# Layer two's dense units at nine to four bodies with three buffers, and a reordered set-up, in a three-layer graph network kernel

**Profile.** One profiled execution on the slowest core, in us unless ns is written; L12 is line 12 of the kernel. 1 busy time (PEld: TensorE's weight loads), 2 busy tenths in 40 slices (PEclk: granted clock), 3 DMA queues, 4 the chain that ended last, 5 costly groups with the idle time before them and its releaser, 6 DMA issues. The chain is left out here.

```text
span 3867.7 us, 66240 instructions
## 1 busy us (share of the span) xinstructions
PE 3327.7 (86%) x19058; PEld 2233.9 (58%) x19058; DVE 1881.6 (49%) x5253; ACT 719.4 (19%) x1438; POOL 2584.6 (67%) x2650
## 2 busy tenths in 40 slices
PE   2257878776999979899999999999787999999996
PEld 2146763333555557766666666666776555555553
DVE  6677767776878745333333233233264333333333
ACT  1204557884000005200000000000003000000002
POOL 4476777665777740377667677677771777777777
PEclk8567556887999989889889898889589999999996
DMA  5514556677777761866566666555546998888864
GB/s 119 149 50 148 186 185 248 246 272 233 208 201 205 195 211 44 294 184 182 168 179 183 170 182 181 174 174 151 171 140 226 276 246 237 235 238 235 222 183 160
DMA packets 770132, 743.90 MB, mean 192 GB/s; under 512 B 57319, under 2 KB 689017, under 8 KB 764522
## 3 DMA queue, kind: packets, MB, share of 16 engines
q1 hardware_dynamic: 672216, 521.86, 45.0%
q0 software_dynamic: 92832, 219.11, 19.6%
q10 hardware_dynamic: 4978, 1.59, 0.2%
HBM read 568.91 MB, written 173.44 MB: 192 GB/s over the span
## 5 line engine op out<-in xcount | busy, mean ns | idle before, releaser
L825 POOL DMA_INDIRECT ring<-table,idx_now x2416 | 2378.5, 984 | 949.5 <-issue 699.6
L1477 DVE TENSOR_TENSOR big<-big,ps 128x32 f32 (+1 forms) x2416 | 484.2, 200 | 1622.6 <-PE ps L1073 1211.0
L1073 PE MATMUL ps<-onehot,ring 128*128 128x32 f32 x6592 | 925.4, 298 | 226.7 <-DMA ring<-table,idx_now 103.5
L1117 PE MATMUL ps<-area 128*128 128x512 f16 (+2 forms) x5018 | 1081.2, 373 | 0.3 <-ACT big L1000 0.3
L1073 PEld LDWEIGHTS ps<-onehot,ring 128*128 128x128 f32 x6592 | 910.6, 219 | 284.3 <-issue 232.9
L1117 PEld LDWEIGHTS ps<-area 128*128 128x128 bf16 x5018 | 524.2, 108 | 488.1 <-issue 114.5
L936 ACT ACTIVATE idx_now<-idx_all 128x5 int32 (+3 forms) x516 | 106.0, 207 | 2595.9 <-PE ps L1073 2578.2
L1089 PE MATMUL ps<-area 128*128 128x392 f16 (+2 forms) x1808 | 382.7, 372 | 122.9 <-ACT big L950 75.4
L950 ACT ACTIVATE big<-ps 128x784 f16<-128x784 f32 x544 | 420.0, 821 | 132.6 <-PE ps L1089 127.5
L1576 DVE TENSOR_TENSOR area<-ps,area 128x1024 f16<-128x1024 f16 x454 | 392.7, 920 | 42.0 <-PE ps L1089 39.8
L1089 PEld LDWEIGHTS ps<-area 128*128 128x128 f16 x1808 | 182.1, 135 | 298.7 <-ACT big L950 177.8
(11 more groups left out here) (154 smaller groups left out, 1936.2 us busy)
## 6 DMA issues: line engine op xcount, KB each, us to landing
edge_count<-big SPq DMA_DIRECT2D x34, 3136.0 KB
area<-edge_count SPq DMA_DIRECT2D x98, 1088.0 KB, 6.7
area<-edge_count SPq DMA_DIRECT2D x98, 640.0 KB, 5.2
big<-edge_count SPq DMA_DIRECT2D x32, 1280.0 KB
ring<-table,idx_now POOLq DMA_INDIRECT x2416
area<-table SPq DMA_DIRECT2D x98, 256.0 KB, 3.3
ring<-input SPq DMA_DIRECT2D x98, 256.0 KB, 2.7
input<-ring SPq DMA_DIRECT2D x48, 512.0 KB, 3.9
```

The costliest lines, as they stand in the source:

```text
L825: pool.indirect_dma_start(out=ring[:, g * n + j, 0:width], out_offset=None, in_=table[layer][:, :], in_offset=bass.IndirectOffsetOnAxis(ap ...
L1073: last = nc.tensor.matmul(to[:, m * W:(m + 1) * W], ring[:, k, m * P:(m + 1) * P], onehot[:, k, :], start=True, stop=True)
L1117: last = nc.tensor.matmul(dense_ps(layer, f, b_)[:, 0:wide].rearrange("p (h c) -> p h c", c=PAIR), plane[:, of:of + P], counts[:, at // PA ...
L1477: V.tensor_tensor(sums, sums, step, ALU.add).then_inc(s_acc[layer], 1)
```

**Timings so far.**

| what | value |
|---|---|
| time, median of 3 (lowest to highest) | 3867.7 us (3865.38 to 3869.25) |
| the profiled execution's own time | 3869.5 us |
| its span | 3867.7 us |
| PE busy | 3327.7 us (86%) |
| DVE busy | 1881.6 us (49%) |
| ACT busy | 719.4 us (19%) |
| POOL busy | 2584.6 us (67%) |
| mean granted clock of TensorE | 0.849 |

**Task.**

```python
h = relu(layernorm(x))
for Wl, bl, Wr, norm in layers:            # widths 128 -> 256 -> 256 -> 128
    agg = segment_sum(h[src], dst)         # sum over the edges of a node
    z = agg / max(degree, 1) @ Wl + bl + h @ Wr
    h = relu(batchnorm(z)) if norm else z  # no norm after the last layer
out = x + h
```

**Modification.** In layer two a turn holds four bodies with nine units in place of two bodies with five, and the units go round in three buffers in place of five. Layer three keeps its turns. In the set-up, the signal that the steps' bounds are turned into columns is given after the first 15 of the 45 small products, and the other two kinds are copied later; the statistics of the second group of blocks stand before the first steps' starts; the scales of a group stand before the clearing of sums that preceded them; and the normalised rows and their transposes are stored two chunks to a DMA, the transposes one pair behind (they were six chunks behind). The lines that only pass a layer on, and the sizes of semaphore lists, are left out here.

```diff
-TURN_PARTS = 2 * PARTS
-TURN_UNITS = 5
-UNIT_AT = (0, 1, 3, 4, 6)
+TURN_BODIES = (None, 4, 2)
+TURN_UNITS = (None, 9, 5)
+UNIT_AT = (None, (0, 1, 3, 5, 7, 8, 10, 12, 14), (0, 1, 3, 4, 6))
+UNIT_BUFFERS = (None, 3, 5)
...
+        def load_of(layer, t, k):
+
+            n = UNIT_BUFFERS[layer]
+            return k % n, t * (TURN_UNITS[layer] // n) + k // n
...
-            T_LAG = DEPTH - 2
...
-            def store_h0T(n, u):
-                sp.wait_ge(s_h0ev, n + 1)
-                sp.dma_start(input_dram[0][ds(n, 1)].rearrange("a p c -> p (a c)"), h0T_stage[:, u, :]).then_inc(s_slot[u], 16)
...
-                if not isinstance(n, int) or n >= T_LAG:
-                    store_h0T(n - T_LAG, (u - T_LAG) % DEPTH)
-            each_chunk(sp, store_h0)
+            T_LAG = 2
+            pairs = (CHUNKS + 1) // 2
+
+            def store_h0T(n, u, count):
+                sp.wait_ge(s_h0ev, n + count)
+                sp.dma_start(input_dram[0][ds(n, count)].rearrange("a p c -> p a c"), h0T_stage[:, u:u + count, :]).then_inc(s_slot[u // 2], 16)
+
+            def store_h0(n, u, t, count):
+                sp.wait_ge(s_h0, (n + count) * 2)
+                sp.dma_start(tb0[:, ds(n * 2, 2 * count), :],
+                             h0_stage[:, u:u + count, :].rearrange("p a (j f) -> p (a j) f", j=2)).then_inc(s_h0_out[u // 2], 16)
                 if not isinstance(n, int) or n >= T_LAG:
+                    store_h0T(n - T_LAG, (u - T_LAG) % DEPTH, 2)
+            each_pair(sp, store_h0)
...
-                            if UNIT_AT[k] == q:
-                                if not (isinstance(t, int) and t == 0):
-                                    sp.wait_ge(s_unit_used, u + (units_before(layer) + 1 - TURN_UNITS))
-                                load_unit(layer, k, unit, p, rows)
+                            if UNIT_AT[layer][k] == q:
+                                if not (isinstance(u, int) and u < UNIT_BUFFERS[layer]):
+                                    sp.wait_ge(s_unit_used, u + (units_before(layer) + 1 - UNIT_BUFFERS[layer]))
+                                load_unit(layer, load_of(layer, t, k)[0], unit, p, rows)
...
-            for k, row in enumerate((bound_row, away_row, grain_row)):
+            for k, row in ((0, bound_row), (1, away_row), (3, grain_row)):
                 for c in range(NCH):
-                    last = nc.tensor.matmul(ps[:, 0, k * NCH + c:k * NCH + c + 1], row[:, c * P:(c + 1) * P], ones[0:1, 0:1],
+                    last = nc.tensor.matmul(ps[:, k % 2, k * NCH + c:k * NCH + c + 1], row[:, c * P:(c + 1) * P], ones[0:1, 0:1],
                                             start=True, stop=True)
-            last.then_inc(s_stepT, 1)
+                if k != 1:
+                    last.then_inc(s_stepT, 1)
...
                 dve.wait_ge(s_stepT, 1)
-                link(V.tensor_copy(step_cols[:, :, :].rearrange("p k c -> p (k c)"), ps[:, 0, 0:3 * NCH]))
-                dve.sem_inc(s_steps_kept, 1)
+                link(V.tensor_copy(bounds, ps[:, 0, 0:NCH]))
                 dve.wait_ge(s_first_row, 16)
...
                 dve.sem_inc(s_step_made, 1)
+                dve.wait_ge(s_stepT, 2)
+                V.tensor_copy(away, ps[:, 1, NCH:2 * NCH])
+                link(V.tensor_copy(grains, ps[:, 1, 3 * NCH:4 * NCH]))
+                dve.sem_inc(s_steps_kept, 1)
...
+            norm_stats(1)
             starts_of_steps()
-            norm_stats(1)
...
                 if g:
+                    norm_scales(g)
                     clear(g - 1)
-                    norm_scales(g)
                 if 0 < g < GROUPS - 1:
                     norm_stats(g + 1)
```

More of the change, by code:

```diff
@@ L94 @@
 assert HBS % 4 == 0 and all((b - a) % 4 == 0 for a, b, _ in COUNT_LOOPS) and UNITS % FIRST_BUFFERS == 1 and 2 * UNIT_TURNS == W and TAIL > UNIT_TURNS
-TURN_PARTS = 2 * PARTS
-TURN_UNITS = 5
-UNIT_AT = (0, 1, 3, 4, 6)
+TURN_BODIES = (None, 4, 2)
+TURN_UNITS = (None, 9, 5)
+UNIT_AT = (None, (0, 1, 3, 5, 7, 8, 10, 12, 14), (0, 1, 3, 4, 6))
+UNIT_BUFFERS = (None, 3, 5)
 OWN_AT = (2, 5, 7)
 LAST_UNITS = PASSES * UNITS
-PASS_TURN = UNITS // TURN_UNITS
-END_TURN = LAST_UNITS // TURN_UNITS
+PASS_TURN, END_TURN = ([n and units // n for n in TURN_UNITS] for units in (UNITS, LAST_UNITS))
 OWN_TURN = CHUNKS // len(OWN_AT)
-assert all(b // 2 > END_TURN for b in BODIES[1:]) and OWN_TURN > PASS_TURN and OWN_TURN < END_TURN
-assert (LAST_UNITS - 1) % TURN_UNITS < TURN_UNITS - 1 and CHUNKS % len(OWN_AT) == 1
+assert all(BODIES[k] > END_TURN[k] * TURN_BODIES[k] and UNIT_BUFFERS[k] in (3, 5) for k in (1, 2)) and PASS_TURN[2] < OWN_TURN < END_TURN[2]
+assert all(n % b == 0 for n, b in zip(TURN_UNITS[1:], UNIT_BUFFERS[1:]))
+assert all((LAST_UNITS - 1) % n < n - 1 for n in TURN_UNITS[1:]) and CHUNKS % len(OWN_AT) == 1
 def gnn_kernel(nc, x, src, dst, Wl0, bl0, Wr0, g0, b0, Wl1, bl1, Wr1, g1, b1, Wl2, bl2, Wr2, out):
@@ L265, in gnn_kernel @@
         rest2 = [ring[:, PER_BODY[2] + b, :] for b in range(max(PER_BODY) - PER_BODY[2])] + [late_rest[:, :]]
-        assert len(rest2) == TURN_UNITS and HID == 2 * OUT_C
+        assert len(rest2) == UNIT_BUFFERS[2] and HID == 2 * OUT_C
         units_of = [[unit_parts(words, DENSE[0], IN_C) for words in first_buffers]]
@@ L270, in gnn_kernel @@
             words = nodes + (4 if layer == 1 else 2) * width
-            assert TURN_UNITS * words <= PADDED
-            units_of.append([unit_parts(area[:, b * words:(b + 1) * words], nodes, width, None if layer == 1 else rest2[b]) for b in range(TURN_UNITS)])
+            assert UNIT_BUFFERS[layer] * words <= PADDED
+            units_of.append([unit_parts(area[:, b * words:(b + 1) * words], nodes, width, None if layer == 1 else rest2[b]) for b in range(UNIT_BUFFERS[layer])])
         def upper(a):
@@ L334, in gnn_kernel @@
         s_h0ev = sem("s_h0ev")
-        s_h0_out = [sem(f"s_h0_out{u}") for u in range(DEPTH)]
+        s_h0_out = [sem(f"s_h0_out{w}") for w in range(DEPTH // 2)]
         s_slot = [sem(f"s_slot{u}") for u in range(DEPTH)]
@@ L358, in gnn_kernel @@
         s_count_out = [sem(f"s_count_out{b}") for b in range(2)]
-        s_unit_counts = [sem(f"s_unit_counts{b}") for b in range(TURN_UNITS)]
-        s_unit_rows = [sem(f"s_unit_rows{b}") for b in range(TURN_UNITS)]
+        s_unit_counts = [sem(f"s_unit_counts{b}") for b in range(max(UNIT_BUFFERS[1:]))]
+        s_unit_rows = [sem(f"s_unit_rows{b}") for b in range(max(UNIT_BUFFERS[1:]))]
         s_unit_split = sem("s_unit_split")
@@ L408, in loads_before @@
             first = sum(first_unit_at(turn, b) is not None for turn in range(TAIL)) if b < FIRST_BUFFERS else 0
-            return (0, first, first + uses(LAST_UNITS, b, TURN_UNITS))[layer]
+            return (0, first, first + (uses(LAST_UNITS, b, UNIT_BUFFERS[1]) if b < UNIT_BUFFERS[1] else 0))[layer]
         def first_unit_at(turn, g):
@@ L518, in dense_turns @@
         def dense_turns(eng, layer, turn):
+            each = TURN_UNITS[layer]
+            pass_turn, end_turn = PASS_TURN[layer], END_TURN[layer]
             def units(t):
-                if isinstance(t, int):
-                    return [(u, divmod(u, UNITS)[0], divmod(u, UNITS)[1]) for u in range(t * TURN_UNITS, min((t + 1) * TURN_UNITS, LAST_UNITS))]
-                return None
+                return [(u, divmod(u, UNITS)[0], divmod(u, UNITS)[1]) for u in range(t * each, min((t + 1) * each, LAST_UNITS))]
             def looped(t, p):
-                return [(t * TURN_UNITS + k, p, t * TURN_UNITS + (k - p * UNITS)) for k in range(TURN_UNITS)]
+                return [(t * each + k, p, t * each + (k - p * UNITS)) for k in range(each)]
             def chunks(t):
@@ L543, in dense_turns, with part_of @@
             alone(0)
[L544 to L549, removed]
+            loop(1, pass_turn, 0)
+            alone(pass_turn)
+            if layer == 1:
+                loop(pass_turn + 1, end_turn, 1)
+            else:
+                loop(pass_turn + 1, OWN_TURN, 1)
+                alone(OWN_TURN)
+                loop(OWN_TURN + 1, end_turn, 1, own=False)
+            for t in range(end_turn, -(-BODIES[layer] // TURN_BODIES[layer])):
                 alone(t)
         def parts_in(layer, t):
-            return PARTS if isinstance(t, int) and t * 2 + 1 == BODIES[layer] else TURN_PARTS
-        def part_of(t, q):
-            i = t * 2 + q // PARTS
+            n = TURN_BODIES[layer]
+            return PARTS * (min(n, BODIES[layer] - t * n) if isinstance(t, int) else n)
+        def part_of(layer, t, q):
+            i = t * TURN_BODIES[layer] + q // PARTS
             return i, q % PARTS, isinstance(i, int) and i
+        def load_of(layer, t, k):
+            n = UNIT_BUFFERS[layer]
+            return k % n, t * (TURN_UNITS[layer] // n) + k // n
         def step_runs():
@@ L601, in _ @@
             tb0 = table[0].rearrange("(b p) f -> p b f", p=P)
-            T_LAG = DEPTH - 2
-            def store_h0T(n, u):
```

(49 more changed lines are left out.)

**Predicted.** The prediction took TensorE to set layer two's pace while units last, then gathers alone, in two strictly successive stages whose gains add. It summed 46 - 10 + 28 = 64 us to 3,804 us, range 3,775 to 3,836.

**Effect.** New time over old: 0.9708, so faster.

The kernel takes 3753.8 us (median of 4 runs, 3749.6 to 3760.6), where the kernel before takes 3868.5 us beside it (3865.4 to 3876.3): a ratio of 0.9708, with a 95% interval of 0.969 to 0.9725. That is 114.7 us less. The profiled execution is the slowest of the four, 3760.6 us with a span of 3758.4 us, so its trace shows 109.3 us of the gain.

What follows compares the result with a forecast made beforehand.

Steps and rivals of the forecast that it cites:

- layer two's term: Layer two's gathers: a body loses a quarter of a unit, so 1,144 us where 1,190 stood, 46 us less.
- GpSimd as the floor: Layer two: GpSimd alone would need 25.2 us a body, just below the 26.0 us expected.
- Three buffers: Layer two: three buffers leave a load about five parts of 6.5 us, which should do.
- The rival: Layer two: three buffers hold splits back, 30 us a body, 130 us more, about 3,970 us; slower given 0.03.
- The inverse degrees: Behind layer two: their three loads, which ran under the tail, now partly stick out, 10 us back.
- The set-up: Before layer one: earlier bounds and shorter ScalarE waits put layer one's gathers 28 us earlier.
- The bounds: Set-up: they come 13 us earlier, as 30 of 45 products fall out of a 19.86 us wait.
- ScalarE's waits: Set-up: three waits of 16.5, 13.9 and 11.4 us shrink, since statistics, scales and stores come sooner.
- the short lag of the transposes: Set-up: transposed stores block SyncE while VectorE makes statistics, so not all of ScalarE's waits go; no separate size.

**Why the prediction fell short.**

The forecast was 3,804 us with a range of 3,775 to 3,836; the kernel took 3,753.8. The direction and the mechanisms held, and the gain was 115 us where 64 had been summed; the step that failed is the size of layer two's term, 46 us in the sum and 75.2 us measured. The main cause of the measured gain is that layer two's units, 2.25 to a body of gathers in place of 2.5, now last to the end of the gathers while TensorE sets the pace: the stage fell from 1,203.9 to 1,128.8 us. With the whole change but 2.5 units to a body (ten to four, five buffers), the stage went back to 1,206.6 us and the kernel to 3,830.5 us; with 2.4 units to a body and the three buffers kept it took 1,201.3 us, so the buffers are not the cause; with this part of the change alone the kernel took 3,785.2 us, 84 us less than before.

**Layer two: the mechanism held, the size was too small.** The step was: a body of 27.8 us loses a quarter of a unit and becomes 26.0 us, so 44 bodies take 1,144 us, where 39.2 bodies at 27.5 us and a tail of 112 us, 1,190 us in all, stood. Both ends were off, by 14 and 15 us. The stretch before was 1,203.9 us from first to last gather: 1,098.7 us until the last unit had ended, 28.0 us a body where the sum had 27.5, and then 105.3 us where it had 112. The 27.5 us in the sum stand without a reason beside the 27.8 us that the forecast itself had read from the trace; 39.2 bodies at 27.8 us would have made up 12 of the 14 us. The bodies after take 25.65 us on the average (25.6 in mid-stage), not 26.0. What the step lacked at this end is TensorE's granted clock. Starts in the trace give a unit 6.49 us and five tiles 2.15 us at full clock (2105.25, 2111.74 and 2113.89 us in the kernel after). From that the time of a body is worked out and set beside the measured one, both from 1700 to 2600 us:

| kernel | units a body | us at full clock | granted clock | quotient | measured us a body |
|---|---|---|---|---|---|
| before | 2.5 | 24.8 | 0.90 | 27.6 | 27.8 |
| ten units to four bodies | 2.5 | 24.8 | 0.89 | 27.9 | 28.0 |
| twelve units to five bodies | 2.4 | 24.2 | 0.89 | 27.2, and 0.5 idle | 27.6 |
| after | 2.25 | 23.2 | 0.91 | 25.5 | 25.6 |
| after, a fifth of the gathers left out | 2.25 | 23.2 | 0.91 | 25.5 | 25.6 |
| layer two's turns alone; after, stores of one chunk; after, signal late | 2.25 | 23.2 | 0.92 | 25.2 | 25.6 |

Five kernels agree to 0.2 us and the last three to 0.4, where a hundredth of the clock, its last digit, makes 0.3. So while units last, the stage is TensorE's work divided by its clock, before and after. The forecast took the clock as given; it was higher at 2.25 units a body than at 2.4 and 2.5, and a hundredth is worth 12 us over 44 bodies (25.6 / 0.91 / 100 x 44). Why the clock is 0.91 to 0.92 at 2.25 and 0.89 to 0.90 at both 2.4 and 2.5 units a body stays open.

**GpSimd as the floor: not reached.** The forecast put GpSimd's own pace at 25.2 us a body, just under the body it expected. After the change GpSimd waited only 8.8 us in 900, as if it had become the pacer. It had not: with one gather of five left out the stage took 1,118.4 us for 1,128.8 (1,123.8 to 1,125.8 in the three other kernels with 2.25 units a body) and the kernel 3,754.3 us, the same time. By these numbers the two engines happen to be balanced within 2%.

**Three buffers: enough, as forecast.** The rival, that three buffers hold the units' splits back and cost 130 us, did not come. TensorE is busy 896.7 of 900 us after the change. With twelve units to five bodies, five parts between two uses of a buffer, TensorE was idle 16.7 us of 900, but none of its waits there is for a unit's load or split: the profile names VectorE's sums and one-hots, ScalarE and its own issue. Fewer than three buffers were not run.

**The inverse degrees: right in size, in part by luck.** 10 us were to come back because their loads no longer run under the tail; the stretch behind layer two grew by 12.2 us. TensorE's first product there comes 22.9 us after the last gather where it came 12.1 us after it; 6.5 of these 10.8 us are the longer wait for the next stage's rows, behind those loads, and 4.4 us, which the forecast did not have, go with the unit and the tiles that TensorE still does when the gathers are over (it ends 10.3 us behind them, 6.6 before). The four other kernels with 2.25 units a body paid 6.7 to 16.1 us.

**The set-up: right in kind, 8 us short.** 28 us were forecast and the first gather came 36.0 us earlier. The bounds came 12.8 us earlier, as forecast (13 us), and with their signal put back behind all 45 small products the first gather came 12.5 us later than after the change; with stores of one chunk and the transposes six chunks behind it came 10.1 us later; what is left, 13.4 us if the parts add, is put down to the order of statistics and scales, which was not run by itself. The forecast saw ScalarE's waits, and ScalarE was indeed done with normalising 30.5 us earlier (135.3 for 165.8). That the short lag of the transposes blocks SyncE while VectorE makes statistics held too: ScalarE's first wait for stores stayed at 12.3 us (16.5 before). The forecast does not name the stores that are still under way when ScalarE is done: the first gather stood 10.2 us behind that point before, 4.8 us after, and 8.6 us in the run with single stores. The Trainium skill's page "DMA: Bandwidth & Descriptors" says under "Rules for kernel authors" to put many small transfers together into one large one; the 10.1 us go the same way, with stores of 128 KB against 256 KB, though that run also put back the longer lag.

**The rest of the miss.** Of 51 us, 29 are layer two's and 8 the set-up's, and the stretch behind layer two took 2 back. 4.8 and 5.9 us came from layer one and the stretch behind it. The stretch behind layer one differs with TensorE's waits and clock at its start (below); layer one took 1,236.8 us in the one trace of the kernel before and 1,230 to 1,234 us in all others, for which no cause was found. The median of the runs lies some 5 us deeper than the profiled execution.

**What to carry to other kernels.**

Where two kinds of work share an engine and one kind runs out early, spread it so that both end together, and size the gain from the whole stage: the tail that goes, and the time a body takes at the clock that the engine is really granted. That an engine hardly waits any more does not make it the pacer; take a fifth of its work away and see whether the stage shortens. What ran under a tail is exposed when the tail goes, so look for the loads that waited for its start.

**What the runs showed that was not expected.**

TensorE's waits and its granted clock move a stage that no edit touches. The stretch between layer one's and layer two's gathers took 206.6 to 206.8 us in three kernels (the one before, and the change with ten units to four bodies and with twelve to five), 204.0 us with the signal put back behind all 45 products, and 200.9 to 201.1 us in the four others, all with the same operations in that stretch. TensorE's timeline at its start (four products to a row), after the change:

```profile
1395.01 1.13 PE L1212 MATMUL ps<-big,w 128*128 128x256 f32 x4 [1.63 <-DVE big L1725]
1395.97 1.03 PE L1219 MATMUL ps<-big,w 128*128 128x256 f32 x4
```

and with ten units to four bodies:

```profile
1397.10 2.07 PE L1212 MATMUL ps<-big,w 128*128 128x256 f32 x4 [3.23 <-DVE big L1725]
1398.96 1.91 PE L1219 MATMUL ps<-big,w 128*128 128x256 f32 x4
...
1403.53 1.03 PE L1212 MATMUL ps<-big,w 128*128 128x256 f32 x4
```

The same four products take 1.0 to 1.1 us in the first and 1.9 to 2.1 us in the second, which runs the first groups at the lower of the two clocks, until 1403.5 us; the stage then keeps one rhythm, and the delay stays to its end. Of the 5.8 us between the two, 2.0 are there when the row starts (25.0 us behind the last gather's end for 23.0), and the rest follows. What stood before differs: TensorE had waited 1.63 us for the first means in the one, 3.23 us in the other. The kernel before waited 3.20 us there and started at the lower clock too, and so did twelve units to five bodies with 3.09 us; with the signal put back the wait was 2.25 us, and only the first two rows were at the lower clock. In layer two the clock falls to 1.2 GHz for some microseconds every now and then although the records show TensorE busy without a gap (0.50 from 2065 to 2070 us after the change, 1.00 from 2105 to 2110), and the mean clock that this leaves, 0.89 to 0.92 in the eight kernels, is part of the stage's price. What sets their number was not found.
